# A decoder block on one Trainium2 core: the wide attention's weights are turned in the projections' bank and multiplied together inside the last iterations of the self attention

### What is the reference?

```python
x = x + self_attention(layernorm(x), Wq, Wk, Wv, Wo)        # 16 heads of 8, rotary, causal
x = x + cross_attention(layernorm(x), ctx, ctx, mask, W_q, W_k, W_v, W_o)   # "wide": 16 heads of 64

# wide: q = x @ W_q (128 x 1024), k = ctx @ W_k, v = ctx @ W_v, out = heads @ W_o
q = split_heads(xq, W_q); k = split_heads(xk, W_k); v = split_heads(xv, W_v)
scores = einsum('bhqd,bhkd->bhqk', q, k) / sqrt(64)
attn = softmax(where(mask, -1e9, scores))
out = einsum('bsf,fd->bsd', merge(einsum('bhqk,bhkd->bhqd', attn, v)), W_o)
```

### What was edited?

All weight halves but the last are now turned through the bank pP, one after the other: halves 0, 2, 1 and 3 in iteration B, then the four groups of contexts in iteration B + 1, then half 4 in iteration B + 2; half 5 goes to a bank of the probabilities. ScalarE keeps halves 0, 1 and 4 and VectorE halves 2, 3 and 5, and each turn through pP waits until the one before it has been copied out. ScalarE copies each group of contexts out behind its half of the probabilities of the same number. The folds move out of the wide stage into iterations B + 2 (r = 0, 1) and B + 3 (r = 2, 3), in the score and probability banks. The three clip steps of VectorE move from iterations B + 1 and B + 2 to behind the drain, ahead of the wide stage's first normalised rows. The order in which two key banks are used is exchanged, and one wait there moves by one key.

```diff
--- before.py
+++ after.py
@@ -637,7 +637,9 @@
 
 
 
-    s = Sems(nc, ctx, "self", "xn xt xtc proj q km vp vf vx sc mx ex pt pt1 ptc pv red nrm ot otc y yc res rope ctx_t ctx_tc turned turn_kept turn_kept_act")
+
+
+    s = Sems(nc, ctx, "self", "xn xt xtc proj q km vp vf vx sc mx ex pt pt1 ptc pv red nrm ot otc y yc res rope ctx_t ctx_tc turned turn_kept turn_kept_act fold fold_kept fold_kept_act")
     PSCALE = 2048.0
     W = 3 * DK + 1
     with ExitStack() as tmp:
@@ -661,9 +663,14 @@
         SC = lambda v: pS[v % 3][:, :, :]
         O = pO[:, 0:H * W].rearrange("p (h w) -> p h w", h=H)
         raw_w = (m.wk_wide, m.wq_wide, m.wv_wide)
-        turn_bank = lambda n: (pS[0], pS[1], pS[2], pP, pT[0], pT[1])[n][:, :, :]
+        turn_bank = lambda n: (pT[1] if n == 5 else pP)[:, :, :]
+        fold_bank = lambda r, odd: (pS[0], pS[1], pS[2], pT[0])[2 * (r % 2) + odd]
         heads = lambda x: x.rearrange("p (h w) -> p h w", h=H)
         N = B + 6
+
+        def folded(r, odd):
+
+            return (m.score_w if r < 2 else m.value_w)[:, bass.ds(8 * (r % 2) + odd, 4, 2), :]
 
         def on_sync(sp):
             loads(sp)
@@ -708,7 +715,7 @@
 
             def turn_context(g):
 
-                wait(pe, s.rope, 2 * B)
+                wait(pe, s.turn_kept, 2)
                 wait(pe, s.ctx_tc, g)
                 for i in range(4):
                     ins = pe.transpose(pP[:, :, :].rearrange("p a b -> p (a b)")[:, i * C2:(i + 1) * C2], m.ctx_raw[:, 4 * g + i, :],
@@ -718,31 +725,56 @@
             def turn_weights(n):
 
                 if n == 0:
-                    wait(pe, s.ex, NG * B)
+                    wait(pe, s.rope, 2 * B)
+                    pe.wait_ge(m.s_rest, m.all_rest)
+                elif n == 5:
+                    wait(pe, s.ptc, NG * B)
+                elif n == 4:
                     wait(pe, s.ctx_tc, 4)
-                    wait(pe, s.ptc, NG * B)
+                else:
+                    wait(*((pe, s.turn_kept_act, 1), (pe, s.turn_kept, 1), (pe, s.turn_kept_act, 2))[(2, 1, 3).index(n)])
                 i, half = divmod(n, 2)
                 for j in range(4):
                     c = 4 * half + j
                     ins = pe.transpose(turn_bank(n)[:, j, :], raw_w[i][:, 128 * c:128 * c + 128], m.ident[:, :])
                 ins.then_inc(s.turned, 1)
 
+            def fold_weights(r):
+
+                wait(pe, s.turn_kept_act, (1, 2, 3, 3)[r])
+                wait(pe, s.turn_kept, (1, 2, 2, 3)[r])
+                if r < 2:
+                    wait(pe, s.ex, NG * B)
+                    wait(pe, s.ptc, NG * B - 1)
+                wait(pe, s.fold_kept, r - 1)
+                wait(pe, s.fold_kept_act, r - 1)
+                for j in range(4):
+                    c = 4 * (r % 2) + j
+                    for odd in range(2):
+                        rows = slice(64 * odd, 64 * odd + 64)
+                        moving = m.wT[rows, 1, c, :] if r < 2 else m.wo_wide[rows, c, :]
+                        ins = pe.matmul(fold_bank(r, odd)[:, j, :], m.wT[rows, 0 if r < 2 else 2, c, :], moving, start=True, stop=True)
+                        if j == 3:
+                            ins.then_inc(s.fold, 1)
+
             for t in range(N):
                 turn(t - 3, 3)
                 scores(t - 2, 1)
                 if t == B:
-                    pe.wait_ge(m.s_rest, m.all_rest)
+                    turn_weights(0)
+                if t == B + 1:
                     turn_context(0)
-                if t == B + 1:
-                    turn_context(2)
+                if t == B + 3:
+                    fold_weights(2)
                 if valid(t - 4):
                     wait(pe, s.nrm, t - 3)
                     wait(pe, s.vf, min(t, B))
                     wait(pe, s.yc, t - 4)
                     pe.transpose(AT, att[:, :], m.ident[:, :]).then_inc(s.ot, 1)
+                if t == B + 2:
+                    fold_weights(0)
                 if t == B + 3:
-                    turn_weights(4)
-                    turn_weights(5)
+                    fold_weights(3)
                 weigh(t - 3, 0)
                 turn(t - 2, 0)
                 weigh(t - 3, 1)
@@ -750,15 +782,21 @@
                     wait(pe, s.otc, t - 3)
                     pe.matmul(Y, attT[:, :], m.wo0[:, :], start=True, stop=True).then_inc(s.y, 1)
                 if t == B:
+                    turn_weights(2)
+                if t == B + 1:
                     turn_context(1)
-                if t == B + 1:
-                    turn_context(3)
+                if t == B + 2:
+                    fold_weights(1)
                 weigh(t - 3, 2)
                 turn(t - 2, 1)
                 weigh(t - 3, 3)
+                if t == B:
+                    turn_weights(1)
+                if t == B + 1:
+                    turn_context(2)
                 if t == B + 2:
-                    for n in range(4):
-                        turn_weights(n)
+                    turn_weights(4)
+                    turn_weights(5)
                 if valid(t):
                     wait(pe, s.xn, t + 1)
                     wait(pe, s.vf, t)
@@ -773,6 +811,10 @@
                     ins.then_inc(s.proj, 1)
                     pe.matmul(V, xnT[:, t % 2, :], m.wv0[:, :], start=True, stop=True).then_inc(s.vp, 1)
                 turn(t - 2, 2)
+                if t == B:
+                    turn_weights(3)
+                if t == B + 1:
+                    turn_context(3)
 
         def on_vector(dve):
             def top(b, g):
@@ -798,6 +840,17 @@
                     scale_op(dve, m, "first", 4, B, i + 7)
                 if B <= t < B + 3 and i < 4:
                     scale_op(dve, m, "wide", 0, B // 2, 4 * (t - B) + i)
+
+            def keep_turned(n, k):
+                wait(dve, s.turned, k)
+                dve.tensor_copy(m.wT[:, n // 2, 4 * (n % 2):4 * (n % 2) + 4, :], turn_bank(n)).then_inc(s.turn_kept, 1)
+
+            def keep_folded(r):
+                wait(dve, s.fold, 2 * r + 2)
+                if r < 2:
+                    dve.tensor_scalar(folded(r, 1), fold_bank(r, 1)[:, :, :], float(HD) ** -0.5, None, ALU.mult).then_inc(s.fold_kept, 1)
+                else:
+                    dve.tensor_copy(folded(r, 1), fold_bank(r, 1)[:, :, :]).then_inc(s.fold_kept, 1)
 
             for t in range(N):
                 if t == 4:
@@ -813,12 +866,17 @@
                 top(t - 2, 3)
                 scale(t, 0)
                 rest(t - 2, 0)
+                if t == B:
+                    keep_turned(2, 2)
                 top(t - 1, 0)
                 scale(t, 1)
                 rest(t - 2, 1)
                 scale(t, 2)
                 top(t - 1, 1)
                 scale(t, 3)
+                if t == B + 2:
+                    keep_folded(0)
+                    keep_folded(1)
                 if valid(t - 3):
                     wait(dve, s.pv, 4 * (t - 2))
                     wait(dve, s.nrm, t - 3)
@@ -830,24 +888,24 @@
                     wait(dve, s.q, t)
                     dve.tensor_tensor(rot[:, 0, :, :], pP[:, 0:2, :], m.rope[:, 0, :, :], ALU.mult).then_inc(s.rope, 1)
                     dve.tensor_tensor(rot[:, 1, :, :], pP[:, 2:4, :], m.rope[:, 1, :, :], ALU.mult).then_inc(s.rope, 1)
-                if t == B + 1:
-                    dve.wait_ge(m.s_rest, m.all_rest)
-                    clip_step(dve, m, 0)
                 if t == B + 2:
-                    clip_step(dve, m, 1)
-                    for n in range(3, 6):
-                        wait(dve, s.turned, n + 1)
-                        dve.tensor_copy(m.wT[:, n // 2, 4 * (n % 2):4 * (n % 2) + 4, :], turn_bank(n)).then_inc(s.turn_kept, 1)
-                    clip_step(dve, m, 2)
+                    keep_turned(5, 6)
+                if t == B + 3:
+                    keep_folded(2)
+                    keep_folded(3)
                 rest(t - 2, 2)
                 scale(t, 4)
+                if t == B:
+                    keep_turned(3, 4)
                 top(t - 1, 2)
                 scale(t, 5)
                 rest(t - 2, 3)
                 if valid(t - 5):
                     wait(dve, s.res, t - 4)
                     row_stats(dve, m, "self", t - 5)
-            dve.wait_ge(s.turn_kept, 3)
+            dve.wait_ge(m.s_rest, m.all_rest)
+            for step in range(3):
+                clip_step(dve, m, step)
             stats_done(dve, m, "self", B)
 
         def on_gpsimd(pool):
@@ -903,15 +961,32 @@
                                pP[:, :, :].rearrange("p a b -> p (a b)")[:, 0:4 * C2].rearrange("p (b k) -> p b k", b=4),
                                ACT.Copy).then_inc(s.ctx_tc, 1)
 
+            def keep_turned(n, k):
+                wait(act, s.turned, k)
+                act.activation(m.wT[:, n // 2, 4 * (n % 2):4 * (n % 2) + 4, :], turn_bank(n), ACT.Copy).then_inc(s.turn_kept_act, 1)
+
+            def keep_folded(r):
+                wait(act, s.fold, 2 * r + 1)
```

(88 more changed lines are left out.)

### What does the profiler show before the change?

One profiled execution on the slowest core, in us unless ns is written; L12 is line 12 of the kernel. 1 busy time (PEld: TensorE's weight loads), 2 busy tenths in 40 slices (PEclk: granted clock), 3 DMA queues, 4 the chain that ended last, 5 costly groups with the idle time before them and its releaser, 6 DMA issues. The chain is left out here.

```text
span 671.1 us, 14226 instructions
## 1 busy us (share of the span) xinstructions
PE 617.9 (92%) x4343; PEld 449.2 (67%) x4358; DVE 472.4 (70%) x1299; ACT 447.4 (67%) x1471; POOL 228.7 (34%) x394
## 2 busy tenths in 40 slices
PE   3999999989999999999878999997799999999998
PEld 1677776666577666666655788776567647776698
DVE  5688888878778778889988988998688701222133
ACT  1699999864667667579646999997477773334400
POOL 2345555410122232234765777772132300000000
PEclk9999999989999999999978999999899999999999
DMA  5500000002465746424000000000300001102002
GB/s 152 163 1 2 2 1 3 1 2 57 107 177 142 176 101 162 105 72 111 6 1 1 2 1 3 2 1 3 94 1 1 0 17 32 32 32 62 16 0 63
DMA packets 56240, 32.06 MB, mean 48 GB/s; under 512 B 2290, under 2 KB 54507, under 8 KB 56171
## 3 DMA queue, kind: packets, MB, share of 16 engines
q1 hardware_dynamic: 55451, 30.69, 17.8%
q10 hardware_dynamic: 720, 0.52, 0.2%
HBM read 20.07 MB, written 11.14 MB: 47 GB/s over the span
## 5 line engine op out<-in xcount | busy, mean ns | idle before, releaser
L2233 DVE TENSOR_TENSOR eo<-ex_pE,b 64x512 f32 (+1 forms) x32 | 22.0, 689 | 90.3 <-PE ex_pE L2200 90.1
L1621 POOL TENSOR_TENSOR wide_prob<-wide_prob,wide_rec 128x385 f32<-128x385 f32 (+1 forms) x48 | 42.4, 884 | 122.2 <-DVE wide_rec L1413 122.2
L890 ACT ACTIVATE self_prob<-self_pS,self_mx 128x128 f32<-128x128 f32 x256 | 74.0, 387 | 13.4 <-DVE self_mx L783 11.8
L2216 ACT ACTIVATE ex_hT<-ex_pH,ex_b 128x512 f32<-128x512 f32 x64 | 42.0, 688 | 57.9 <-DVE ex_b L2226 41.4
L600 ACT ACTIVATE cross_prob<-bank,cross_mx 128x77 f32<-128x77 f32 x256 | 63.5, 356 | 4.3 <-DVE cross_mx L524 4.1
L2200 PEld LDWEIGHTS ex_pE<-w,ex_hT 128*128 128x128 f32 x512 | 58.3, 192 | 3.3 <-issue 3.3
L1679 ACT ACTIVATE wide_prob<-wide_prob,wide_mx 128x77 f32<-128x77 f32 x192 | 51.7, 350 | 12.4 <-DVE wide_mx L1405 12.1
L2200 PE MATMUL ex_pE<-w,ex_hT 128*128 128x128 f32 x512 | 58.3, 275 | 0.0
L2189 PE MATMUL ex_pH<-slotsT,w 128*128 (+1 forms) x128 | 56.2, 593 | 1.1 <-DVE slotsT L2089 1.1
L783 DVE TENSOR_REDUCE self_mx<-self_pS 128x4 f32<-128x512 f32 x64 | 43.7, 683 | 14.3 <-remote 9.5
L531 DVE SCALAR_TENSOR_TENSOR cross_p<-bank,cross_p 77x512 f16<-77x512 f32 x64 | 43.6, 683 | 8.6 <-ACT cross_p L607 8.4
(11 more groups left out here) (256 smaller groups left out, 1583.0 us busy)
## 6 DMA issues: line engine op xcount, KB each, us to landing
wide_mixed<-wide_mixed_hbm SPq DMA_DIRECT2D x16, 576.0 KB, 4.3
wide_mixed_hbm<-wide_made SPq DMA_DIRECT2D x10, 512.0 KB
w<-in_L_ffn_w_dram SPq DMA_DIRECT2D x16, 256.0 KB, 2.9
wide_mixed_hbm<-wide_made SPq DMA_DIRECT2D x6, 384.0 KB
x<-in_x_dram SPq DMA_DIRECT2D x4, 256.0 KB, 3.3
out_dram<-cb_res SPq DMA_DIRECT2D x4, 256.0 KB, 2.3
wide_mixed_hbm<-wide_made SPq DMA_DIRECT2D x6, 128.0 KB
wide_mixed_hbm<-wide_made SPq DMA_DIRECT2D x7, 104.0 KB
```

The lines of the kernel that those rows point to most:

```text
L890: ins = act.activation(prob[:, g, i, :], SC(v)[:, i, :], ACT.Exp, bias=mx[:, g, i:i + 1])
```

### How long did it take before?

| what | value |
|---|---|
| device time, median of 3 | 673.76 us (671.78 to 675.85) |
| the profiled execution's own time | 673.28 us |
| its span | 671.1 us, 14226 instructions |
| PE busy | 617.9 us, 92% |
| DVE busy | 472.4 us, 70% |
| ACT busy | 447.4 us, 67% |
| POOL busy | 228.7 us, 34% |
| iteration of the self attention in its steady part, from the turn of the attention rows at 120.47 us to that at 128.26 us | about 7.8 us |
| DVE, a 128x512 reduction in float32 (L783) | mean 683 ns |

### What was predicted before the run?

The prediction took TensorE as 92% busy and full after the drain, where it waits for ScalarE and VectorE. The first key at 155.1 + 5.3 = 160.4 us against 155.4 made it 5 us slower: 678.4 us, range 673.5 to 682.

### What happened to the run time?

The edit cost 1.4% of the run time.

The changed kernel takes 682.97 us (680.02 to 684.32, 4 runs) against 672.77 us of the kernel before (4 runs, measured anew with it). The ratio is 1.0138, interval 1.0111 to 1.0166: slower by about 9.3 us by the ratio, 10.2 us by the medians. The profiled execution took 684.32 us, its span is 682.2 us. 678.4 us was predicted, with 682 us as the upper end of the range.

The account below looks back on a forecast made before the run.

Parts of the forecast that it names:

- the clip steps: Ahead of the wide stage's first normalised rows: three steps of 1.07 us each, about 3.1 us, that TensorE waits for.
- the order of the waits and what they cost at full clock: Iterations B and B + 1: eight turns pass one bank in series behind copies, delaying about 3.2 and 2.1 us.
- the size of the drain's delay: End of the drain: the last turn of probabilities starts near 147.5 us instead of 142.20, 5.3 us of delay.
- the gain is used up: Before the wide stage: folds done 5 us sooner, but first rows turned near 155.1 us even without delay, as before.
- The sum: At the first key: 155.1 + 5.3 = 160.4 us against 155.4, so 5 us slower.
- the work behind the first key at the same speed as before: Wide stage from the first key on: TensorE is full, so the 5 us loss stays as it is.

### Why the direction was right and the size was half

The change made the kernel 1.0138 times as long (1.0111 to 1.0166), 682.97 us against 672.77. The main cause of the loss is the chain of eight turns through the one bank in the last iterations of the self attention, by two effects of about equal size. In what follows, ways are counted from the turn of the attention rows in iteration B, the first iteration without a new batch. At full clock the chain brings the last turn of probabilities 5.3 us later; the folds, now placed among the last turns, give back 2.7 us, and the clip steps at their new place take 2.0, so the first key of the wide attention comes 4.6 us late. And the chain's waits let TensorE's clock fall to about two thirds from 134 to 155 us, which delays the first key by another 5.5 us, 10.2 us in all.

- **Right: the order of the waits and what they cost at full clock.** The prediction followed the new program order against the old timeline and found 3.2 us of delay in iteration B and 2.1 us in iteration B + 1, 5.3 us up to the last turn of probabilities. With the waits filled by needless transposes, which kept the clock at 1.00, iteration B took 12.02 us against 8.83 before, 3.2 us more, iteration B + 1 took 7.71 against 6.14, 1.6 us more, and the last turn came 19.29 us along the way against 13.94, 5.3 us late. With the four halves copied unturned, and so no transposes of halves and only 0.19 us of waiting for their copies in iteration B, that iteration took 7.99 us, and the kernel 676.97 us.

- **Wrong: the size of the drain's delay, 5.3 us.** This step priced every turn, score and fold at the durations of the full clock and so put the cost of a lower clock at nothing. In the changed kernel the last turn of probabilities came 23.23 us along the way against 13.94 before, 9.3 us late. The waits left TensorE busy for 4.26 of 6 us from 128 to 134 us and 3.95 of 6 in the next window, the granted clock fell to 0.71 and then 0.67 and 0.65, and the same work behind each wait took longer: four transposes 1.06 us instead of 0.60, the score matmuls 2.08 instead of 1.13, the first fold 2.08 instead of 1.16. With 80 needless transposes in the waits the clock stayed at 1.00, the first key came 5.5 us sooner on the same count (3.9 us of it up to the last turn), and the kernel took 677.28 us, 5.7 us less than the changed one. The Trainium skill, "TensorE: Matmul & The Clock Gate", section "What's actually happening", says that the engine is throttled by default and that activity releases it, between 1.2 and 2.4 GHz; the trace agrees, with 1.00 in the filled waits and 0.67 in the empty ones. The same page of the Trainium skill, section "HAM oscillation — how this bites in real kernels", describes waits after which each next tile starts cold; the six keys behind the 4.03 us of idle time agree, with 3.22 us, and with 1.73 us when that time was filled.

- **A warning that was in the rows.** The kernel before had such a stretch itself: a granted clock of 0.66 from 145 to 150 us, behind a window from 140 to 145 us in which TensorE was busy for 3.38 of 5 us. The prediction added waits to the drain and didn't ask what they would do to the clock.

- **Right in its place, a little high in its size: the clip steps.** They were priced at 3.1 us ahead of the first normalised rows; they took 2.44 us there, from 161.03 to 163.47 us. Four of their instructions, of 0.38 to 0.41 us each in the kernel before, took 0.23 us. With them put back alone, TensorE idled for 1.64 us instead of 4.03 ahead of the wide attention, and the kernel took 678.98 us. At full clock they were worth 2.0 us to the first key (29.84 us against 31.82), and 1.2 us in the median, which is within the spread of the runs.

- **Right: the gain is used up.** The prediction had the last turns and folds done 7.8 us behind the last turn of probabilities and the first normalised rows turned 12.9 us behind it, so that nothing is won. Before, these were 13.2 and 13.1 us. With the clock at 1.00 the folds were done 7.9 us behind it and the first rows were turned after 12.4 us (146.62 to 158.98 us). In the changed kernel the folds were done 9.4 us behind it, but 4.03 us of idle time follow. The sum had 5.0 us for the first key, 160.4 against 155.4, where its 155.1 is the turn of the first rows and not the key; at full clock 4.6 us were measured.

- **Wrong: the work behind the first key at the same speed as before.** The sum took TensorE as full and unchanged from there on. The first six keys cost 1.5 us more in the changed kernel (3.22 against 1.72 us), again by the clock.

Not settled: how much of each wait is owed to the one bank and how much to the place of the copy in ScalarE's program. Before the last half turned in iteration B, TensorE idled for 2.28 us, while the copy that it waited for takes 0.62 us and started 3.6 us after its half had been turned; no run here gave the halves a second bank or the copies another place. Also open is why the way to the first key and the whole time differ by up to 2 us in single kernels; the profile is one execution, and the runs of one kernel spread by 2 to 5.5 us. Where the halves aren't turned, iteration B + 1 takes 9.05 us; by the 7.71 us that the same chain took at full clock, an estimate is 1.6 us for the contexts' chain and 1.3 us for the clock.

### What carries over to other kernels?

Work moved into idle time has to pass through something; if that is one bank, each piece waits for the copy of the one before, and the copy waits for its turn in the copying engine's program. Where TensorE already waits between short pieces of work (before the change it was busy for 12.75 of 17 us from 128 to 145 us), price a new wait twice: once as itself, and once as what the work on the path takes at the low clock (here 5.3 us up to the last turn of probabilities, and 5.5 us up to the first key). A quick test is to fill the waits with needless transposes into a bank that nobody reads at that time: if the kernel gets faster, it is the clock. And look at what stands in an engine's program ahead of the first instruction of the next stage: 2.4 us of another layer's preparation there was idle time of TensorE.

### What did the hardware show that had not been expected?

- Adding 80 transposes to TensorE made the kernel 5.7 us faster (682.97 to 677.28 us). Its busy share from 134 to 155 us rose to 19.76 of 21 us, and the granted clock there from 0.67 to 1.00.
- The low clock came in the middle of the drain and lasted for 20 us, although TensorE was never idle for more than 2.28 us at a time between 128 and 155 us.
- The clip steps run faster back to back at the end than among the drain's work: L337 took 0.23 us there and 0.41 us before, L338 0.23 and 0.38 us. In the kernel before, these two ran from 142.85 to 143.67 us, beside two tensor operations of GpSimd from 142.77 to 143.59 us, and L341 and L342 were as slow (0.41 and 0.38 us) beside two more, from 146.52 to 147.35 us; L336 and L340, just ahead of them, took 0.21 us. With the clip steps put back the same four were slow again beside GpSimd's work, and behind the drain, where GpSimd was idle, none was. That the one slows the other is not shown by a run of its own.
